# Attention and routed experts: GpSimd's logit pieces moved out of some pairs, one statistic from ScalarE, one add moved behind a nine-column operation

**Trace summary.** How to read it: one execution, slowest core, us unless ns; L and a number is a source line. 1 busy time by engine, 2 the same in 40 slices (tenths; PEclk the granted TensorE clock), 3 DMA queues, 4 the chain that set the end, 5 groups by cost and what they waited for, 6 DMA issues and landing times.

```text
span 1149.7 us, 26362 instructions
## 1 busy us (share of the span) xinstructions
PE 966.0 (84%) x7780; PEld 710.4 (62%) x7781; DVE 961.1 (84%) x2102; ACT 776.7 (68%) x2055; POOL 725.1 (63%) x1204
## 2 busy tenths in 40 slices
PE   7999999999999999999857642122779999999994
PEld 6988888888888888888523221112645555555552
DVE  4999999999999999999777777888867777777773
ACT  3569998898888988889774355514655555555552
POOL 6777778687786877868349960000056666676664
PEclk9999999999999999999887775566879999999998
DMA  5547767677777767767484100000045555455541
GB/s 172 161 133 238 254 226 252 227 256 243 233 243 237 257 228 248 240 225 253 161 320 145 71 1 0 0 0 0 5 139 169 166 169 165 158 173 171 167 148 42
DMA packets 59325, 192.45 MB, mean 167 GB/s; under 512 B 10462, under 2 KB 10462, under 8 KB 59232
## 3 DMA queue, kind: packets, MB, share of 16 engines
q1 hardware_dynamic: 42912, 143.30, 37.3%
q0 software_dynamic: 16320, 47.98, 13.0%
HBM read 103.43 MB, written 93.32 MB: 171 GB/s over the span
## 4 chain that ended last, share of the span: by engine, by line
PE 44%; POOL 19%; DVE 16%; issue 14%; ACT 4%; POOLq 1%; DMA 1%; SPq 0%; DVEq 0%; ACTq 0%
PE bank L1412 6%; PE q_banks L1426 4%; PE q_banks L1427 4%; PE q_banks L1428 4%; PE bank L1450 3%; POOL big L630 3%; POOL y L471 3%; PE q_banks L1450 3%; POOL qT L595 2%; POOL qT L586 2%; PE bank L1623 2%; DVE y_pair L953 2%; PE q_banks L1645 2%; PE q_banks L1646 2%; PE q_banks L1647 2%
## 5 line engine op out<-in xcount | busy, mean ns | idle before, releaser
L1426 PE MATMUL q_banks<-w_hi,y_pair 128*128 128x200 f16 x1024 | 257.5, 251 | 5.2 <-DVE g_lo L977 4.0
L1428 PE MATMUL q_banks<-w_hi,y_pair 128*128 128x200 f16 x1024 | 257.5, 251 | 0.0
L1427 PE MATMUL q_banks<-w_lo,y_pair 128*128 128x200 f16 x1024 | 257.5, 251 | 0.0
L630 POOL DMA_INDIRECT big<-out_dram,idx_g x104 | 106.9, 1028 | 174.1 <-ACT idx_g L864 141.1
L686 ACT ACTIVATE y_pair<-bank 128x512 f16<-128x512 f32 x256 | 152.9, 597 | 65.8 <-PE bank L1412 62.5
L953 DVE TENSOR_TENSOR y_pair<-bank,y_pair 128x512 f16<-128x512 f32 x256 | 175.1, 684 | 25.8 <-ACT y_pair L686 25.0
L693 ACT ACTIVATE squares<-big,mvx 128x512 f16<-128x512 f32 x256 | 183.6, 723 | 13.2 <-DVE big L964 13.0
L1412 PE MATMUL bank<-ident,y 128*128 128x128 f32 x1024 | 156.1, 276 | 6.0 <-POOL y L471 5.5
L1412 PEld LDWEIGHTS bank<-ident,y 128*128 128x128 f32 x1024 | 124.5, 141 | 56.5 <-POOL y L471 15.3
L943 DVE BATCH_NORM_STATS2 stats<-big 128x6 f32<-128x512 f32 x220 | 150.1, 683 | 0.0
L621 POOL DMA_INDIRECT out_dram<-big,idx_s x100 | 102.3, 1023 | 71.7 <-issue 69.6
(11 more groups left out here) (300 smaller groups left out, 2580.7 us busy)
## 6 DMA issues: line engine op xcount, KB each, us to landing
big<-in_L_attn_x_dram SPq DMA_DIRECT2D x128, 512.0 KB, 4.4
out_dram<-big SPq DMA_DIRECT2D x128, 512.0 KB, 2.9
big<-in_L_ffn_experts_dram SPq DMA_DIRECT2D x8, 1024.0 KB, 5.3
big<-out_dram,idx_g POOLq DMA_INDIRECT x104, 3.4
out_dram<-big,idx_s POOLq DMA_INDIRECT x100, 2.8
big<-in_L_attn_wo_dram SPq DMA_DIRECT2D x2, 128.0 KB, 2.7
big<-in_L_attn_wq_dram SPq DMA_DIRECT2D x1, 128.0 KB, 2.6
big<-in_L_attn_wk_dram SPq DMA_DIRECT2D x1, 128.0 KB, 2.7
```

Of the source, the lines that this page charges most:

```text
L630: pool.indirect_dma_start(xg[:, j], None, rows, bass.IndirectOffsetOnAxis(ap=idx_g[:, j:j + 1], axis=0), bounds_check=B * N - 1, oob_is_er ...
L1426: nc.tensor.matmul(o, y_hi[:, k % 4, f], w_hi[:, c, w], start=c == 0, stop=False)
L1427: nc.tensor.matmul(o, y_hi[:, k % 4, f], w_lo[:, c, w], start=False, stop=False)
L1428: ins = nc.tensor.matmul(o, y_lo[:, k % 4, f], w_hi[:, c, w], start=False, stop=c == CH - 1)
```

**Old kernel.**

- time, median of 3: 1148.98 us (1148.66 to 1149.12)
- the profiled execution: own time, span: 1151.47 us, 1149.7 us
- busy share of the span: PE, DVE, ACT, POOL: 84%, 84%, 68%, 63%
- granted TensorE clock, mean: 0.916
- from 160 to 260 us: PE, DVE, ACT, POOL busy: 97.60, 95.16, 89.27, 81.00 us
- granted clock in this stretch: 1.00

**Reference program.**

```
x = x + attention(layernorm(x))        # x: 8 x 4096 x 512, float32
x = x + experts(layernorm(x))

attention:  Q, K, V = x wq^T, x wk^T, x wv^T           # 64 wide
            energy  = K^T V, one per batch              # 64 x 64, no softmax
            out     = sqrt(3 / 64) (Q energy) wo^T
experts:    gates = sinkhorn(x gate_w), 8 rounds        # 8 experts
            each expert takes the 512 tokens of a batch with the highest gates,
            multiplies them by its 512 x 512 matrix; rows taken twice: the last stands
```

**Modification.** In pairs with ACT's x statistics, GpSimd runs no logit piece; the piece waits for the next other pair. For the second tile of such a pair GpSimd no longer makes minus the mean: ScalarE writes it, in one more activation beside the mean. For the first tile the order of two GpSimd operations is turned. In steps with G, VectorE runs the rest of the pair's products and the nine logit columns of G's rest before the second sum `add(m, 1)`, which stood before both.

```diff
--- before.py
+++ after.py
@@ -222,6 +222,7 @@
         act_junk = win_list[:, 0:E // P].rearrange("p b l -> p (b l)")
         sum_x = sb("sum_x", [P, 1], F32)
         shift_x = sb("shift_x", [P, 1], F32)
+        minus_x = sb("minus_x", [P, 2], F32)
 
         x_v = x.rearrange("b (p g t) e -> b g p t e", p=P, t=2)
         o_v = out.rearrange("b (p g t) e -> b g p t e", p=P, t=2)
@@ -445,10 +446,12 @@
                     v, m, r = vpx[:, h, i:i + 1], nm[:, h, i:i + 1], rs[:, k:k + 1]
                     if i == 0:
                         pool.wait_ge(s_mv, dve_tiles(q, 1))
+                        nc.gpsimd.tensor_scalar(m, mvx[:, k, 0:1], -1.0, None, ALU.mult).then_inc(s_pool, 1)
                     else:
+                        n = act_tiles(q) % 2
+                        m = minus_x[:, n:n + 1]
                         pool.wait_ge(s_xv, act_tiles(q + 1))
-                    nc.gpsimd.tensor_scalar(v, mvx[:, k, 1:2], LN_EPS, SY ** -2, ALU.add, ALU.mult).then_inc(s_pool, 1)
-                    link(nc.gpsimd.tensor_scalar(m, mvx[:, k, 0:1], -1.0, None, ALU.mult), 1)
+                    link(nc.gpsimd.tensor_scalar(v, mvx[:, k, 1:2], LN_EPS, SY ** -2, ALU.add, ALU.mult), 1 - i)
                     link(nc.gpsimd.tensor_tensor(r, v, mhalf[:, 0:1], ALU.pow))
                     pool.wait_ge(s_T, k - 3)
                     nc.gpsimd.tensor_scalar(y0[:, k % 4], xr[:, q % RING, i], m, r, ALU.add, ALU.mult).then_inc(s_y, 1)
@@ -568,7 +571,7 @@
                 normalise(q)
                 if q >= START and (q - START) % PB == 0:
                     work = assemble((q - START) // PB)
-                if work:
+                if work and not second_by_act(q):
                     next(work, None)
             for _ in work:
                 pass
@@ -705,6 +708,8 @@
 
                 act.wait_ge(s_xs, act_tiles(q) + 1)
                 nc.scalar.activation(mvx[:, 2 * q + 1, 0:1], sum_x[:, :], ACT.Copy, scale=1.0 / E)
+                n = act_tiles(q) % 2
+                nc.scalar.activation(minus_x[:, n:n + 1], sum_x[:, :], ACT.Copy, scale=-1.0 / E)
                 nc.scalar.activation(shift_x[:, :], sum_x[:, :], ACT.Copy, scale=-E ** -1.5).then_inc(s_xm, 1)
 
             def x_variance(q):
@@ -972,11 +977,13 @@
                 nc.vector.tensor_tensor(en[:, :, :], p_en[:, D:2 * D].unsqueeze(1).to_broadcast([P, 2, D]),
                                         en_half[:, :].unsqueeze(1).to_broadcast([P, 2, D]), ALU.add).then_inc(s_ec, 1)
 
-            def g_rest(b, s):
+            def g9_rest(b, s):
                 dve.wait_ge(s_gh, 2 * b + 1)
                 nc.vector.scalar_tensor_tensor(g_lo[:, b % 2, E:E + NA2], p_qkv[(s + 1) % 2][:, 0:NA2],
                                                OUT_SCALE * SLOG / (SQ * SQ), g_hi[:, b % 2, E:E + NA2],
                                                ALU.mult, ALU.subtract).then_inc(s_g9, 1)
+
+            def g_rest(b, s):
                 dve.wait_ge(s_gh, 2 * b + 2)
                 nc.vector.scalar_tensor_tensor(g_lo[:, b % 2, 0:E], p_out[0][:, :], OUT_SCALE / (SQ * SQ),
                                                g_hi[:, b % 2, 0:E], ALU.mult, ALU.subtract).then_inc(s_gl, 1)
@@ -1003,11 +1010,14 @@
                     rest(s + 1, 0)
                 if s + 3 < NPAIR:
                     x_stats(s + 3, 0)
-                if m >= 0:
+                if m >= 0 and not g_step:
                     add(m, 1)
                 if s < NPAIR:
                     qkv_rest(s)
                 if g_step:
+                    g9_rest(s // PB - 1, s)
+                    if m >= 0:
+                        add(m, 1)
                     g_rest(s // PB - 1, s)
                 if s + 1 < NPAIR:
                     rest(s + 1, 1)
```

**Forecast.** The prediction took TensorE to bound the first stage, busy 97.60 of the 100 us from 160 to 260 us. Its terms, 4 + 2 - 1 = 5 us won, gave 1144.0 us, with a range of 1140.5 to 1148.0 us.

**Effect.** The edit saved 1.1% of the run time.

The changed kernel takes 1136.27 us (median; 1135.01 to 1136.42 us in four runs) against 1149.01 us before: 12.74 us less, ratio 0.9887 with a 95% interval of 0.987 to 0.9904.

What follows compares the result with a forecast made beforehand.

Steps and rivals of the forecast that it cites:

- two waits of TensorE in the first stage: First stage: TensorE waits for G's nine-column rest, some 4 us to go, and for GpSimd's normalised tiles, 2 us.
- GpSimd's part: Pairs with ACT's statistics lose the logit piece and one 232 ns operation; 2 us of TensorE's 4.2 us tile wait goes.
- Half, since the pieces still run in the other pairs: TensorE's wait for normalised tiles: only about half of 4.2 us goes, because logit pieces remain in other pairs.
- The forecast's example: Logit piece of 1.10 us on GpSimd, cited as one the chain passes through in pairs with ACT's statistics.
- The order in the steps with G: VectorE's second sum leaves the chain ahead of the nine columns; about 0.6 us of each of seven waits, some 4 us.
- The seventh 0.6 us: TensorE's seventh wait, 1.5 us, taken as one for G's nine-column rest; about 0.6 us of it should go.
- Minus the mean on ScalarE: Pairs with ACT's statistics: GpSimd loses one operation of 232 ns, within the 2 us; ScalarE's added activation is small.
- The price of the late first piece: Batches whose first logit piece comes a pair later make ScalarE wait; about 1 us lost.
- strongest way to a slower time: Late first pieces hold up ScalarE's roots and the pipeline, 8 us over two batches, 1152 us; slower by over 0.2%: 0.07.

**Why the prediction was too small.**

The forecast was 1144.0 us, 5 us less, from two waits of TensorE in the first stage; the kernel took 1136.27 us, 12.7 us less. The two causes and the direction were right. Two terms of the sum were mis-sized, and a third, the price of a late piece, was not there.

**The main cause: the place of the logit pieces.** With the pieces kept out of the pairs with ScalarE's statistics, and nothing else changed, the kernel took 1142.23 us against 1149.11 us, 6.9 us less, and TensorE's wait for GpSimd's tiles from 100 to 575 us fell from 4.2 us to none. The forecast had given all of GpSimd's part 2 us, half of the 4.2 us of wait on the matmuls' rows. Both steps of that were wrong. "Half, since the pieces still run in the other pairs" failed because the other pairs had room: an ordinary pair took GpSimd 3.03 us of a 4.14 us step, one with ScalarE's statistics 4.26 us, so only there was a piece too much. (The forecast's example, a piece of 1.10 us at 395.39 us, ran behind an ordinary pair and stays there with the change; the one behind the long pair was the next, of 1.34 us.) Since the edit also spreads a batch's ten pieces over 59.3 us instead of 40.0 us, it stays open whether their place or the thinner run counts. And 4.2 us was not the price of the late tiles. The late tile at 404.50 us cost its step 1.12 us (4.79 us against 3.67 us with the change), where the matmul's row shows 0.90 us of wait and the weight load's 1.39 us. In all, the matmuls' rows give 4.2 us in eight waits, the loader's 13.6 us in 22, and the steps lost 7.7 us. Four transposes stand in the records with 0.60 us and take 0.44 us in the chain, so a recorded end can lie 0.16 us late; that would hide the beginning of a wait, and a shorter wait wholly. The Trainium skill says of this, in "Perfetto Trace Analysis", section "Tensor Engine Instruction (MATMUL, LD_WEIGHTS)", that the end of a TensorE instruction is estimated and not observed; this trace agrees, by the 0.60 and 0.44 us.

**The order in the steps with G.** The forecast took 0.6 us of each of seven waits, 4 us. With the order alone changed, the kernel took 1143.51 us against 1149.11 us, 5.6 us less. The mechanism was as forecast: the second sum (0.69 us) went out of the chain between G's product and the next projection, and the rest of the products ran under G's product. Each of the first six steps gave about 0.84 us, just what the weight loads' rows had shown (5.0 us in six waits), where the matmuls' rows show 4.0 us. The seventh 0.6 us was misread: the wait of 1.5 us behind the last G ended with VectorE's rest of G's 512 columns, not with the nine columns, and is still there with 1.4 us. At the same granted clock of 1.00 that step took 4.69 us in the old order and 4.62 us in the new one, 0.07 us less.

**Minus the mean on ScalarE.** The forecast counted it as a help. Alone it gave 5.05 us, but on top of the moved pieces nothing by the steps (7.71 us against 7.74 us): both make up the same lateness. So in the change as it stands this part could be left out, as far as these traces show; the medians, 1140.61 us with both and 1142.23 us with the pieces alone, don't settle the last 1.6 us, of which 0.9 us remains between runs of the same mean granted clock.

**The price of the late first piece.** The forecast took 1 us off for two batches whose first piece comes a pair later, and its strongest way to a slower time was the same delay at 8 us. With the pieces alone moved, the lead over the kernel before stays at 1.64 us from step 53 to step 55, and at 5.68 to 5.69 us from step 101 to step 103, the steps of these two batches: the price is nothing. The kernels with the added ScalarE operation lose 0.05 to 0.07 us there.

**What to carry to other kernels.**

What a stall on TensorE costs is best read by laying steps of equal work side by side, the stalled against the unstalled; for the late tiles the wait on the matmuls' rows came out too small here (4.2 us against 7.7 us) and the one on the weight loads' rows too large (13.6 us), while behind G the loads' 5.0 us were right. Before side work is put between an engine's deadlines, each of its turns is to be held against the step: the engine's mean load said nothing of the lateness (GpSimd was busy 81 of 100 us), the turn of 4.26 us against a step of 4.14 us did. Holding the pieces back behind those long turns was enough here; a thinner run of pieces with the same total was not tried apart from it. Two remedies for one lateness did not add up here, two for different waits did: run them alone and together. And a listed releaser can be the wrong one: the wait that was put down to the nine columns ended 0.1 us after another operation.

**What the runs showed of the hardware.**

TensorE's granted clock in the thin stretch behind the last tiles was not the same from profile to profile: 0.51, that is 1.2 GHz, in three of the six profiled kernels (before, after, and four with parts of the change) and near 1.00, 2.4 GHz, in three. Ahead of it TensorE had been busy with full steps and then had only the second products and G; that is so in all six, and what made the difference is not shown. The matmuls of 512 columns in the traces before and after (start, us):

```profile
564.82 0.63 PE L1450 MATMUL bank<-g_hi,qT 128*128 128x512 f16 x1
...
565.25 0.63 PE L1450 MATMUL bank<-g_lo,qT 128*128 128x512 f16 x1
```

```profile
550.59 0.38 PE L1460 MATMUL bank<-g_hi,qT 128*128 128x512 f16 x1
...
550.80 0.38 PE L1460 MATMUL bank<-g_lo,qT 128*128 128x512 f16 x1
```

One starts 0.43 us behind the other before and 0.21 us after. The Trainium skill gives 426.7 and 215.7 ns for 512 columns at the two clocks, in "TensorE: Matmul & The Clock Gate", section "Wait — 56ns, not 53.3ns?"; these traces agree. So two single profiles of kernels that differ elsewhere can lie 2 us apart by this stretch alone.
